# A leaky tanh stack: preparation reordered, head in fp16, seven identity products at the start

**Profile.** One profiled execution on the slowest core, in us unless ns is written; L12 is line 12 of the kernel. 1 busy time (PEld: TensorE's weight loads), 2 busy tenths in 40 slices (PEclk: granted clock), 3 DMA queues, 4 the chain that ended last, 5 costly groups with the idle time before them and its releaser, 6 DMA issues.

```text
span 865.0 us, 10958 instructions
## 1 busy us (share of the span) xinstructions
PE 849.9 (98%) x4007; PEld 402.4 (47%) x4007; DVE 676.9 (78%) x745; ACT 720.2 (83%) x992; POOL 6.9 (1%) x20
## 2 busy tenths in 40 slices
PE   6999999999999999999999999999999999999997
PEld 4544444444445444444445444444444544444444
DVE  6797778877897777777887878778798787778876
ACT  4489889898887989989787898989878798898983
POOL 3000000000000000000000000000000000000000
PEclk9999999999999999999999999999999999999998
DMA  4000000000000000000000000000000000000000
GB/s 131 1 1 1 1 1 0 1 25 1 1 1 12 1 1 1 1 0 25 1 1 1 13 1 1 1 1 1 1 0 1 13 1 1 0 1 1 2 1 12
DMA packets 6364, 5.61 MB, mean 6 GB/s; under 512 B 412, under 2 KB 6312, under 8 KB 6312
## 3 DMA queue, kind: packets, MB, share of 16 engines
q1 hardware_dynamic: 6144, 4.92, 1.8%
q10 hardware_dynamic: 168, 0.01, 0.0%
HBM read 3.88 MB, written 1.05 MB: 6 GB/s over the span
## 4 chain that ended last, share of the span: by engine, by line
PE 95%; DVE 2%; ACT 1%; DMA 0%; issue 0%; POOL 0%; ACTq 0%; POOLq 0%
PE ps L193 92%; PE ps L381 1%; ACT tgt L480 1%; DVE t_lo L622 1%; PE ps L295 1%; DVE t_hi L620 0%; DMA bias_rows<-in_L_rec_bs_dram 0%; PE ps L286 0%; DVE row_max L523 0%; DVE tgt L616 0%; POOL back L256 0%; DVE g L659 0%; ACT u_sb L425 0%; POOL wn_rows L250 0%; DVE xT_lo L536 0%
## 5 line engine op out<-in xcount | busy, mean ns | idle before, releaser
L480 ACT ACTIVATE tgt<-ps,bias,back 128x512 f32<-128x512 f32 x616 | 461.7, 775 | 105.5 <-PE ps L193 104.4
L622 DVE SCALAR_TENSOR_TENSOR t_lo<-tgt,t_hi 128x1024 f16<-128x1024 f32 x308 | 377.3, 1225 | 159.5 <-ACT t_hi L498 152.0
L193 PE MATMUL ps<-t_lo,w_hi 128*128 128x512 f16 x1248 | 473.7, 380 | 0.7 <-DVE t_lo L622 0.7
L193 PE MATMUL ps<-t_hi,w_hi 128*128 128x512 f16 x1248 | 473.8, 380 | 0.0
L193 PE MATMUL ps<-t_hi,w_lo 128*128 128x512 f16 x1248 | 473.7, 380 | 0.0
L193 PEld LDWEIGHTS ps<-t_lo,w_hi 128*128 128x128 f16 x1248 | 122.4, 98 | 148.9 <-DVE t_lo L622 1.6
L193 PEld LDWEIGHTS ps<-t_hi,w_lo 128*128 128x128 f16 x1248 | 122.3, 98 | 147.6 <-issue 0.7
L193 PEld LDWEIGHTS ps<-t_hi,w_hi 128*128 128x128 f16 x1248 | 122.2, 98 | 145.8 <-issue 0.8
L620 DVE TENSOR_SCALAR t_hi<-tgt 128x1024 f16<-128x1024 f32 x217 | 149.0, 687 | 4.6 <-ACT tgt L480 4.2
L480 ACT ACTIVATE tgt<-u_sb,bias 128x512 f32<-128x512 f32 x192 | 127.0, 710 | 0.0
L648 DVE SCALAR_TENSOR_TENSOR g<-tgt,g 128x1024 f32<-128x1024 f32 x99 | 120.6, 1218 | 0.6 <-ACT tgt L480 0.6
(11 more groups left out here) (71 smaller groups left out, 152.1 us busy)
## 6 DMA issues: line engine op xcount, KB each, us to landing
x_rows<-in_r_x_dram SPq DMA_DIRECT2D x4, 512.0 KB, 3.5
w_rows<-in_L_rec_Ws_dram SPq DMA_DIRECT2D x5, 256.0 KB, 5.5
out_dram<-y_sb SPq DMA_DIRECT2D x4, 256.0 KB, 2.2
w_in_rows<-in_L_rec_W_in_dram SPq DMA_DIRECT2D x1, 256.0 KB, 4.4
head_rows<-in_L_rec_W_head_dram SPq DMA_DIRECT2D x1, 128.0 KB, 5.5
b_head_all<-in_L_rec_b_head_dram SPq DMA_DIRECT2D x1, 64.0 KB, 5.1
w_scale<-in_L_rec_scales_dram ACTq DMA_DIRECT2D x1, 2.5 KB, 3.4
bias_rows<-in_L_rec_b_in_dram ACTq DMA_DIRECT2D x1, 1.0 KB
```

The source lines that it names most:

```text
L193: last = nc.tensor.matmul(out, w[:, k, cols], v[:, k, :], start=(start and k == 0 and i == 0), stop=(k == HB - 1 and i == len(ops) - 1), s ...
L480: nc.scalar.activation(tgt[l][:, parity, o, :], source, ACT.Tanh, bias=bias[:, 1 + l, o:o + 1], scale=scale).then_inc(tanh_done[l], 1)
L622: nc.vector.scalar_tensor_tensor(out=t_lo[l][:, parity], in0=t, scalar=T_UP[w], in1=t_hi[l][:, parity], op0=ALU.mult, op1=ALU.subtract).th ...
```

**Timings so far.**

| what | value |
|---|---|
| median of 3 runs | 869.33 us (869.33 to 869.74) |
| time of the profiled execution | 866.77 us |
| its span | 865.0 us |
| TensorE (PE) busy | 849.9 us, 98% |
| ScalarE (ACT) busy | 720.2 us, 83% |
| VectorE (DVE) busy | 676.9 us, 78% |
| mean granted TensorE clock | 0.994 |

**Task.**

```python
x_emb = x @ W_in.T + b_in                      # x (2048, 256)
Wsc = Ws * scales[:, None, None]               # Ws (5, 256, 256)
h0 = jnp.zeros((L, x.shape[0], H), x.dtype)
def step(h, _):
    pre = jnp.concatenate([x_emb[None], h[:-1]], axis=0)
    tgt = jnp.tanh(jnp.einsum('lbi,loi->lbo', pre, Wsc) + bs[:, None, :])
    return 0.5 * h + 0.5 * tgt, None
h_final, _ = jax.lax.scan(step, h0, None, length=30)
y = h_final[-1] @ W_head.T + b_head            # W_head (128, 256)
```

**Modification.**

- Seven float32 products of the identity with itself, into a PSUM bank not used then, as soon as the identity is made; the biases' transpose moves behind that of the first matrix.
- The three passes of a product change their order: the four that read the high half come first for each output block, then the two that read the low half, with a wait of their own. A layer's product waits for `t_hi` alone to begin.
- The shared columns become fp16 halves (three passes in the place of one in float32), made in four parts, one of them ahead of the first step and three between the layers of steps 1 and 2.
- The head's weights and states become fp16 halves with scaled rows; the head's preparation moves from ahead of the first step to steps 6 to 9. Writing `y` takes two VectorE operations in the place of one.
- On ScalarE the float32 copies of the layers' weights go, and the copy of layer 4's high half moves into the first step. Layer 1 reads PSUM for two waves, and `keep_u` moves behind them. The scaling of layer 1's rows moves from VectorE to GpSimd.

Core of the diff:

```diff
-        head_hi = sb("head_hi", [P, HB, OUT], f32r)
-        head_lo = sb("head_lo", [P, HB, OUT], f32r)
+        head_hi = sb("head_hi", [P, HB, OUT], f16)
+        head_lo = sb("head_lo", [P, HB, OUT], f16)
-        h4_hi = sb("h4_hi", [P, HB, CH], f32r)
-        h4_lo = sb("h4_lo", [P, HB, CH], f32r)
+        h4_hi = sb("h4_hi", [P, HB, CH], f16)
+        h4_lo = sb("h4_lo", [P, HB, CH], f16)
...
+            for _ in range(WARM_UPS):                 # 7
+                nc.tensor.matmul(ps[:, WARM_BANK, 0:P], ident[:], ident[:], start=True, stop=True)
+            transpose_matrix(0)
             pe.wait_ge(bias_rows_in, 32)
...
-            transpose_matrix(0)
-            transpose_x(0)
...
+                if i == 0:
+                    transpose_x(0)
...
             transpose_matrix(3)
+            pe.wait_ge(w_lo_done[1], 1)
+            product_u(0)
             transpose_matrix(4)
-            pe.wait_ge(w_lo_done[1], 1)
-            pe.wait_ge(head_rows_in, 16)
-            for k in range(HB):
-                last = nc.tensor.transpose(ps[:, HEADT_BANK, k * OUT:(k + 1) * OUT],
-                                           head_rows[:, k * P:(k + 1) * P], ident[:])
-            last.then_inc(head_T, 1)
-            product_u(0)
-            for l in range(2, L):
-                pe.wait_ge(w_full_done[l], 1)
-            shared_columns(1)
-            for l in range(2, L):
-                pe.wait_ge(w_lo_done[l], 1)
-            pe.wait_ge(head_lo_done, 1)
+            shared_columns(0)
...
         def layer(l, n):
-                pe.wait_ge(split_done[l - 1], m + 1)
+                pe.wait_ge(hi_part[l - 1], m + 1)
...
-                    passes(ps[:, Z_BANK[l] + o, :], w_hi[:, l], w_lo[:, l], t_hi[l - 1][:, parity],
-                           t_lo[l - 1][:, parity], o, w == 0).then_inc(mm_done[l], 1)
+                    for k in range(HB):
+                        passes_hi(ps[:, Z_BANK[l] + o, :], w_hi[:, l], w_lo[:, l], t_hi[l - 1][:, parity], o, k, w == 0)
+                    if o == 0:
+                        pe.wait_ge(split_done[l - 1], m + 1)
+                    for k in range(HB):
+                        last = pass_lo(ps[:, Z_BANK[l] + o, :], w_hi[:, l], t_lo[l - 1][:, parity], o, k)
+                    last.then_inc(mm_done[l], 1)
...
-                if c == 0 and i + 2 < LAST:
-                    shared_columns(i + 2)
+                    if (s, l) == (1, 2):
+                        shared_columns(1)
+                    elif (s, l) == (1, 3):
+                        shared_columns(2)
+                    elif (s, l) == (2, 3):
+                        shared_columns(3)
+                if s == HEADT_AT:
+                    transpose_head()
...
-                nc.vector.tensor_tensor(y_sb[:, c], ps[:, HEAD_BANK, :].rearrange("p (n o) -> p n o", o=OUT),
-                                        b_head_all[:].unsqueeze(1).broadcast_to([P, TPC, OUT]),
+                nc.vector.tensor_tensor(y_scaled[:], ps[:, HEAD_BANK, :].rearrange("p (n o) -> p n o", o=OUT),
+                                        head_back[:].unsqueeze(1).broadcast_to([P, TPC, OUT]),
+                                        ALU.mult).then_inc(y_scaled_done, 1)
+                dve.wait_ge(y_scaled_done, c + 1)
+                nc.vector.tensor_tensor(y_sb[:, c], y_scaled[:], b_head_all[:].unsqueeze(1).broadcast_to([P, TPC, OUT]),
                                         ALU.add).then_inc(y_done, 1)
```

More of the change, by code:

```diff
@@ L55, in leaky_tanh_stack @@
     T0_UP = 2.0 ** TOP
+    H4_UP = 2.0 ** (TOP - 1)
+    G_UP = 2.0 ** (TOP - 1)
+    COLUMNS = [(1, 2, 2), (1, 3, 4), (2, 3, 4), (3, 4, 4)]
+    FROM_PSUM = 2
     ctx = ExitStack()
@@ L98, in leaky_tanh_stack @@
         ident = sb("ident", [P, P])
+        headn_rows = sb("headn_rows", [P, H])
+        head_diag = sb("head_diag", [P, OUT])
+        ones = sb("ones", [P, P])
+        head_back = sb("head_back", [P, OUT])
+        y_scaled = sb("y_scaled", [P, TPC, OUT])
         b_head_all = sb("b_head_all", [P, OUT])
@@ L105, in leaky_tanh_stack @@
         scale_down = sb("scale_down", [P, L])
+        head_max = sb("head_max", [P, 1])
+        head_guard = sb("head_guard", [P, 1])
+        head_up = sb("head_up", [P, 1], i32)
+        head_pow = sb("head_pow", [P, 1], i32)
         row_max = sb("row_max", [P, L, HB])
@@ L114, in leaky_tanh_stack @@
         g_col = sb("g_col", [P, LAST, HB])
+        g_hi = sb("g_hi", [P, LAST, LAST, HB], f16)
+        g_lo = sb("g_lo", [P, LAST, LAST, HB], f16)
         y_col = sb("y_col", [P, LAST, HB])
@@ L123, in leaky_tanh_stack @@
         SETUP_BANK = 0
-        BIAS_BANK, A_BANK, HEADT_BANK = 2, 4, 5
-        W_BANK = [3, 5, 7, 2, 3]
+        BIAS_BANK, A_BANK, HEADT_BANK = 5, 4, 0
+        W_BANK = [3, 7, 5, 4, 6]
         A_BIAS_AT = 64
-        COL_BANK = 1
+        COL_BANK = 7
+        FIRST_T0_BANK = 2
+        WARM_BANK, WARM_UPS = 1, 7
         w_rows_in = [sem(f"w_rows_in{l}") for l in range(L)]
@@ L149, in leaky_tanh_stack @@
         head_T = sem("head_T")
-        w_full_done = [sem(f"w_full_done{l}") for l in range(L)]
+        head_max_done = sem("head_max_done")
+        head_guard_done = sem("head_guard_done")
+        head_pow_done = sem("head_pow_done")
+        headn_done = sem("headn_done")
+        head_diag_done = sem("head_diag_done")
+        head_back_done = sem("head_back_done")
+        y_scaled_done = sem("y_scaled_done")
+        w_full_done = sem("w_full_done")
         w_hi_done = [sem(f"w_hi_done{l}") for l in range(L)]
@@ L161, in leaky_tanh_stack @@
         col_g = sem("col_g")
+        col_hi = sem("col_hi")
+        col_lo = sem("col_lo")
         h_col_ready = sem("h_col_ready")
@@ L187, in flat, with passes_hi, pass_lo @@
             return ap.rearrange("p a b -> p (a b)")
-        def passes_of_half(out, weights_hi, weights_lo, moving_hi, moving_lo, o, k, start):
+        def passes_hi(out, weights_hi, weights_lo, moving_hi, o, k, start):
             cols = slice(o * P, (o + 1) * P)
[L191 to L197, removed]
-            for k in range(HB):
-                last = passes_of_half(out, weights_hi, weights_lo, moving_hi, moving_lo, o, k, start)
-            return last
+            nc.tensor.matmul(out, weights_hi[:, k, cols], moving_hi[:, k, :], start=(start and k == 0), stop=False,
+                             skip_group_check=True)
+            nc.tensor.matmul(out, weights_lo[:, k, cols], moving_hi[:, k, :], start=False, stop=False,
+                             skip_group_check=True)
+        def pass_lo(out, weights_hi, moving_lo, o, k):
+            cols = slice(o * P, (o + 1) * P)
+            return nc.tensor.matmul(out, weights_hi[:, k, cols], moving_lo[:, k, :], start=False, stop=(k == HB - 1),
+                                    skip_group_check=True)
         def folds_until(n):
@@ L245, in _ @@
             pool.wait_ge(scale_in, 16)
-            for l in range(2, L):
+            for l in range(1, L):
                 pool.wait_ge(row_pow_done[l], 2)
@@ L257, in _ @@
                                         HALF * 2.0 ** (-p - 1), None, ALU.mult).then_inc(back_done, 1)
+            nc.gpsimd.memset(ones[:], 1.0).then_inc(head_diag_done, 1)
+            pool.wait_ge(head_pow_done, 2)
+            nc.gpsimd.tensor_scalar(head_diag[:], ident[:], head_pow[:].bitcast(f32), HALF * HALF / H4_UP, ALU.mult,
+                                    ALU.mult).then_inc(head_diag_done, 1)
         BACKS = TOP - LEAST + 2
@@ L274, in transpose_matrix, with shared_columns @@
                 last.then_inc(w_T[l], 1)
[L276 to L282, removed]
+            def shared_columns(part):
+                r, first, end = COLUMNS[part]
+                pe.wait_ge(col_lo, 1 if r == 1 else part + 1)
+                if part > 0:
+                    pe.wait_ge(col_y, part)
+                for l in range(first, end + 1):
+                    if r == 1:
+                        pe.wait_ge(w_lo_done[l], 1)
                     for o in range(HB):
-                        at = (l - 1) * HB + o
+                        at, cols = (l - 1) * HB + o, slice(o * P, (o + 1) * P)
+                        out = ps[:, COL_BANK, at:at + 1]
                         for k in range(HB):
-                            last = nc.tensor.matmul(ps[:, COL_BANK, at:at + 1],
-                                                    w_full[:, l, k, o * P:(o + 1) * P],
-                                                    g_col[:, l - 2, k:k + 1], start=(k == 0), stop=(k == HB - 1))
+                            high, low = g_hi[:, r - 1, l - 2, k:k + 1], g_lo[:, r - 1, l - 2, k:k + 1]
+                            nc.tensor.matmul(out, w_hi[:, l, k, cols], low, start=(k == 0), stop=False)
+                            nc.tensor.matmul(out, w_hi[:, l, k, cols], high, start=False, stop=False)
+                            last = nc.tensor.matmul(out, w_lo[:, l, k, cols], high, start=False, stop=(k == HB - 1))
```

(200 more changed lines are left out.)

49 lines of the change are left out of this document (19 added, 30 removed).

**Outcome.** New time over old: 0.9977, so close to no change.

| what | before | after |
|---|---|---|
| median of 7 runs each | 869.33 us (869.25 to 870.74) | 866.84 us (865.46 to 868.43) |
| ratio after to before | | 0.9977, 95% interval 0.9967 to 0.9986 |
| span of the profiled execution | 865.0 us | 864.7 us |
| TensorE busy | 849.9 us | 845.4 us |

The change wins 0.23%, about 2.5 us, where 9.4 us were forecast. The profiled execution of before took 866.77 us, 2.6 us under its own median, so the two spans lie closer together than the two medians; between the profiles, places are compared and not spans.

What follows compares the result with a forecast made beforehand. TensorE was taken to bound the kernel, busy without a gap from 270 to 845 us. Start 4.5, heads 3.9 and end 1 sum to 9.4 us won, so 860 us, 8 times in 10 between 856.5 and 863.5.

Steps and rivals of the forecast that it cites:

- The start wins 4.5 us, waits of the filling pipeline included.: First layer's beginning: most column products later, start on a sooner high half alone; 4.5 us with clock and waits counted.
- less new waits while the pipeline fills: Kernel's beginning: a deduction of unstated size, beside the columns' fp16 passes, within the 4.5 us put for the start.
- Part of the clock's loss comes back.: From 25 to 30 us the granted clock of 0.66 costs about 1.7 us; part of that was to be regained.
- Each head wins 1.3 us in fp16, 3.9 us for three.: Three heads within the stream: 24 products take 2.7 us per head; fp16 was estimated to need half.
- The end wins 1 us net.: Last head gains about 1.3 us, a short low-half wait goes, a second operation writing y costs 0.69 us.
- The strongest way to the other side: Start's clock falls again, fp16 heads no quicker, spread columns and VectorE work delay filling; about 872 us; slower given 0.02.

**Why the prediction was right or wrong.**

The forecast was 860 us: 4.5 us won at the start, 3.9 us in the heads, 1 us at the end. Measured were 866.84 us, against 869.33 before. What took the gain back is one wait. In the changed kernel the last shared columns lie in a PSUM bank that layer 4 accumulates in, layer 4's first product waits until VectorE has read them, and VectorE's program does that 0.15 us read behind three splits. TensorE stands idle for 6.20 us, from 39.4 to 45.6 us. With nothing changed but the place of that read, ahead of the splits, the kernel took 858.77 us (ratio to before 0.9873, against 0.9977): that is the main cause, and it is shown.

Point by point:

- *The start wins 4.5 us, waits of the filling pipeline included.* The step that failed is the part that said "less new waits while the pipeline fills": it set these waits small against a gain of 3.7 us (2.4 for beginning on the high half alone, 1.3 for that half coming sooner) plus part of the lost clock, and did not follow the new wait on the columns to VectorE's place for it. The rest of the step held: the first layer's product starts at 21.17 in place of 25.87, 4.7 us sooner in these two executions. At the end of layer 4's first product the changed kernel is 4.76 us late (50.36 against 45.60), so 9.5 us were lost between the two places, 6.2 of them in the idle stretch and 2.2 in the twelve single products, at half clock, that make up layer 4's first. Smaller new waits are there too, as 1.06 us before 33.16 for the columns' low half: with the read moved, the way between the two places still took 1.8 us more than before (21.56 against 19.73 us).
- *Part of the clock's loss comes back.* In the profile it did not. The fall of before (0.66 from 25 to 30 us) became 0.77 and 0.89 in the two windows from 20 to 30, about the same 1.7 us, and a second one came: 0.50 from 45 to 50 us, where the twelve products took 4.76 us and would need 2.6 us. With the idle stretch filled by 28 products of no use, the clock there was 1.00, the twelve took 2.6 us, and the kernel took 864.77 us: the idle stretch brought the fall. The Trainium skill, "TensorE: Matmul & The Clock Gate", Part 1: The HAM clock gate, says that the throttled state is the default and that activity releases it; by that rule a TensorE kept busy keeps its clock, and the run with the filled gap agrees (1.00 in place of 0.50).
- *Each head wins 1.3 us in fp16, 3.9 us for three.* Right: the lateness against before falls from 4.8 to 3.5 to 2.2 us over the first three heads.
- *The end wins 1 us net.* Right in size: 2.2 us late at the third head, less 1.3 us for it, is 0.9 us late, and the last store is issued 0.3 us ahead of before (862.10 against 862.42), so the end wins 1.2 us, the second operation on `y` (0.69 us) paid for.
- *The strongest way to the other side*, 872 us, had the spread columns hold up the filling pipeline. The start did go that way, 4.8 us late in the profiles and about 2.6 us by the medians; but the heads, which it took to be no quicker, won, so the sum stayed below before. It was given too little weight.

The gain of the reordering itself was, if anything, forecast too small: with the read moved, the whole was 11.2 us in place of 9.4 (858.77 us against 869.94 for the kernel before, measured beside it). With 5.1 us for heads and end, about 6 us of it are the start's, against 4.5. What the identity products bring to it could not be told: without them, the read moved likewise, the kernel took 858.94 us.

**What to carry to other kernels.**

A wait that a change adds is priced by where the awaited operation stands in the other engine's program, and what stands ahead of it there; its own duration (0.15 us here) said nothing. Where a buffer is reused by the main stream, put the read that frees it ahead of the stream's bulk work in its engine's order. And the idle stretch of TensorE in the filling pipeline was paid for twice here: 6.2 us of waiting, and about 2.2 us of half clock behind it.

**What the runs showed of the hardware that was not expected.**

- With seven float32 products of the identity while the first transfers were under way, the four products of the folded first weights took 1.13 us in place of 2.07 and the eight transposes of `x` 1.04 us in place of 1.91, between two executions; in a second execution with them these took 1.13 and 1.09 us, but in a third 2.08 and 1.64 us. The granted clock is given as 1.00 from 5 to 10 us with and without them, so what made the difference stays open. The kernel's times with and without them, the column read moved in both, were 858.77 and 858.94 us.
- The granted clock's fall between 20 and 30 us comes and goes with the execution: 0.86 and 0.80 in the run with the column read moved, 1.00 and 1.00 in the run with 28 idle-filling products from 38 us on, though the programs of these two kernels are the same up to there. Why it stays away in some is open. It is worth at most 1.7 us, and the single runs of the changed kernel lie up to 3 us apart (865.46 to 868.43 us).
- A product one column wide cost 0.025 us from start to start in fp16 (33.16 to 33.75 for 24 of them), and about 0.11 us in float32 (24 from 23.20 to the next product's start at 25.87, in the kernel before); three fp16 passes were cheaper than one in float32.
